# A two-layer graph network on one core: the second layer's picks read PSUM, its products use one bank, and sums wait for one group ahead

**Profile.** One profiled execution on the slowest core, in us unless ns is written; L12 is line 12 of the kernel. 1 busy time (PEld: TensorE's weight loads), 2 busy tenths in 40 slices (PEclk: granted clock), 3 DMA queues, 4 the chain that ended last, 5 costly groups with the idle time before them and its releaser, 6 DMA issues. The chain is left out here.

```text
span 1388.1 us, 35307 instructions
## 1 busy us (share of the span) xinstructions
PE 1204.0 (87%) x8474; PEld 982.9 (71%) x8474; DVE 1149.0 (83%) x4534; ACT 991.3 (71%) x3437; POOL 1029.0 (74%) x1327
## 2 busy tenths in 40 slices
PE   6886999976999898888899871899999999999997
PEld 3434777753766666666677651899888888999987
DVE  8997677785999999999989982589878878888887
ACT  6884777741778888888888872567776767776666
POOL 5776999977777777777777724777777777777770
PEclk9997999986999999999999985899999999999999
DMA  4004999954899999999999964255555555555553
GB/s 131 1 1 136 289 290 284 287 180 138 266 307 317 329 326 324 322 321 309 312 297 312 318 212 136 66 144 157 160 156 144 157 153 148 159 160 144 156 151 108
DMA packets 267869, 288.28 MB, mean 208 GB/s; under 512 B 27228, under 2 KB 179655, under 8 KB 267659
## 3 DMA queue, kind: packets, MB, share of 16 engines
q1 hardware_dynamic: 148490, 131.12, 31.4%
q10 hardware_dynamic: 94080, 102.99, 21.2%
q0 software_dynamic: 25088, 51.63, 15.0%
HBM read 182.66 MB, written 102.96 MB: 206 GB/s over the span
## 5 line engine op out<-in xcount | busy, mean ns | idle before, releaser
L1120 PEld LDWEIGHTS bank<-ring,pick 128*128 128x128 f32 x3344 | 404.0, 195 | 159.3 <-issue 158.5
L621 POOL DMA_INDIRECT ring<-table,src_use x392 | 392.2, 1001 | 155.2 <-issue 148.2
L1120 PE MATMUL bank<-ring,pick 128*128 x3344 | 430.5, 283 | 82.6 <-DMA ring<-table,src_use 33.1
L621 POOL DMA_INDIRECT gath<-table,src_use x392 | 382.4, 976 | 129.0 <-issue 120.5
L876 DVE TENSOR_TENSOR pick<-iota,rel 128x512 f32<-128x512 f32 x209 | 135.0, 690 | 115.4 <-PE bank L1120 108.4
L1346 ACT ACTIVATE agg<-bank,scales 128x128 f32<-128x128 f32 x392 | 112.1, 368 | 159.7 <-PE bank L1120 159.7
L647 POOL TENSOR_SCALAR h<-xb,rs,nb 128x128 f32<-128x128 f32 x392 | 171.5, 450 | 14.7 <-DVE nb L777 14.4
L1286 ACT ACTIVATE q<-ya,scales 128x128 f32<-128x128 f32 x392 | 125.3, 390 | 73.1 <-DVE scales L910 62.4
L1318 ACT ACTIVATE h<-x,bi,sc 128x128 f32<-128x128 f32 x392 | 161.3, 493 | 0.6 <-ACT h L1318 0.5
L1076 PE MATMUL bank<-w,hT 128*128 128x128 f32 x784 | 156.7, 282 | 1.8 <-DVE hT L995 1.0
L876 DVE TENSOR_TENSOR pick<-bank,rel 128x512 f32<-128x512 f32 x209 | 134.0, 686 | 23.6 <-issue 12.8
(11 more groups left out here) (134 smaller groups left out, 2178.4 us busy)
## 6 DMA issues: line engine op xcount, KB each, us to landing
xb<-in_x SPq DMA_DIRECT2D x196, 256.0 KB, 4.7
table<-ya ACTq DMA_DIRECT2D x98, 258.0 KB, 3.9
ya<-table SPq DMA_DIRECT2D x98, 258.0 KB, 4.6
edge<-in_edgeT SPq DMA_DIRECT2D x98, 256.0 KB
x_dram<-x ACTq DMA_DIRECT2D x98, 256.0 KB
table<-h ACTq DMA_DIRECT2D x98, 256.0 KB
xb<-x_dram SPq DMA_DIRECT2D x98, 256.0 KB
out<-x ACTq DMA_DIRECT2D x98, 256.0 KB
```

What stands on the lines that cost most here:

```text
L621: pool.indirect_dma_start(out=dst, out_offset=None, in_=table, in_offset=bass.IndirectOffsetOnAxis(ap=col, axis=0)).then_inc(landed, 16)
L1120: return mm(sums_out(layer, par, j), pick[:, par, k * T + j, :], ring_flat[:, k * w:][:, bass.ds(place[j], w)], start=k == 0 and j % in_ba ...
```

**Starting point.**

| what | us or share |
|---|---|
| time, median of 3 runs (lowest to highest) | 1392.33 (1387.72 to 1394.73) |
| the profiled execution's own time | 1389.91 |
| its span in the trace | 1388.1 |
| TensorE matmul busy in the span | 1204.0 (87%) |
| VectorE busy | 1149.0 (83%) |
| ScalarE busy | 991.3 (71%) |
| GpSimd busy | 1029.0 (74%) |
| 500 to 700 us (layer 0): GpSimd instructions; DMA share | 157; 1.00 |
| 1100 to 1300 us (layer 1): GpSimd instructions; DMA share | 154; 0.55 |
| 1300 to 1388 us (end of layer 1): GpSimd instructions | 44 |

**Task.**

```python
h = relu(layernorm(x))
# layer 0
transf = h @ W_node + b_node;  edg = edge_attr @ W_edge + b_edge
norm = rsqrt(send_deg)[src] * rsqrt(recv_deg)[dst]
msgs = norm[:, None] * relu(transf[src] + edg)
agg = segment_sum(msgs, dst, n) + relu(transf + root_emb) / recv_deg[:, None]
x = x + relu(agg)
# layer 1
h = relu(layernorm(x))
agg = segment_sum((h * norm1)[src], dst, n) * norm1
out = concatenate([h, agg], 1) @ weight + bias
x = x + out / sqrt(sum(out * out, axis=1))
```

**Modification.** REACH goes from 3 to 2, and with it LAG, the step of the sums in layer 0, from 4 to 3, and the bound AHEAD of the flag from 9 to 5. The sums of group n in both layers wait for the messages of group n + 1 in place of n + 2. The copy of the ring's first two places behind its end (`repeat_first`) falls one step later in layer 1, so the call before the loop goes away. Before layer 1, VectorE copies the `iota` row into bank 3, and layer 1's picks read it there. Bank 3 was the second bank of the products; these now have bank 2 alone, and the product of group n waits for the bias addition of group n - 1 in place of n - 2.

```diff
-REACH = 3
+REACH = 2
 LAG = REACH + 1
...
                     V.tensor_tensor(x1[:, slot, :, :],
-                                    bank[2 + slot % 2][:, :].rearrange("p (j f) -> p j f", f=D),
+                                    bank[2][:, :].rearrange("p (j f) -> p j f", f=D),
...
                     need(dve, S["o_seg"], n - 1)
-                    picks(n, third, slot % 2, iota[:, 0:P], S["o_pick"])
+                    picks(n, third, slot % 2, bank[3][:, 0:P], S["o_pick"])
...
+            link(V.tensor_copy(bank[3][:, 0:P], iota[:, 0:P]))
             rounds(dve, layer1_step, 7)
...
-                    need(pe, S["o_sum"], n - 1)
-                    affine(bank[2 + slot % 2], None, [(hT[:, slot % 2, :], w1[:, 0, :]),
+                    need(pe, S["o_sum"], n)
+                    affine(bank[2], None, [(hT[:, slot % 2, :], w1[:, 0, :]),
...
-            repeat_first(S["r_in0"], 64)
             rounds(act, layer1_step, 8)
```

**After the run.** Change in run time: -1.7%.

The changed kernel takes 1366.24 us (median of 4 runs, 1363.88 to 1368.84) against 1390.93 us for the kernel before on the same chip: a ratio of 0.9829, 95% interval 0.9808 to 0.9851. It is 24.7 us faster. The profiled executions differ by 21.1 us in span, 1388.1 against 1367.0 us; the one of the changed kernel took 1368.84 us and was the slowest of its four.

What follows compares the result with a forecast made beforehand. GpSimd's gathers were taken to bound layer 1; 1392 - 16 (picks) - 4.8 (layer 1's drain) - 4.5 (layer 0's drain) = about 1367 us. The range was 1350 to 1384 us at 8 in 10.

Steps and rivals of the forecast that it cites:

- GpSimd as the bound of layer 1: Layer 1: GpSimd's gathers and issue gaps fill the stretch and set the pace, 5.22 us per group of four.
- The picks as disturbers of GpSimd: Layer 1: a gather starting inside a pair of picks took 1.27 us, the next 0.95; PSUM-row picks might disturb no longer.
- The size of that term: Layer 1's gathers: return to about 0.95 us saves 20 us over 98 groups, counted as 16 because of TensorE's pace.
- The shorter reach: Both layers' drains: no change of pace while GpSimd bounds it; one group less, 4.5 us in layer 0, 4.8 in layer 1.
- covered and charged nothing: Layer 1's products on one bank: waiting for VectorE's addition is covered by its idle time, some 0.8 us per group.
- the saving at the end of layer 1: After layer 1's last gather: two sums remain in place of three, 4.8 us less.
- The way to end slower: Layer 1: VectorE's addition slips behind the sums, TensorE waits about 0.4 us a group, near 1420 us; slower by over 0.5%: 0.06.

**Why the prediction was right.**

**The main cause.** The kernel went from 1390.9 to 1366.2 us mainly because layer 1's picks (VectorE's comparisons that make the 0/1 matrices) no longer read two operands from SBUF. Such a pick held up a GpSimd gather that started while it ran, and GpSimd's gathers, issued one after the other, set the pace of layer 1. With the picks' row alone put back into SBUF the kernel took 1384.2 us: 18.0 of the 24.7 us were gone. The mean gather of layer 1 was 1,001 ns before, 955 after, and 1,002 with the row put back; 392 gathers at 46 ns less are 18.0 us. The rest came from the shorter reach, which lets the sums wait for one group of messages ahead in place of two: with the long reach alone put back the kernel took 1375.5 us, 9.3 us more. The two together are more than 24.7 us; part of the difference is what the single product bank costs at the end, as told below.

**GpSimd as the bound of layer 1: right.** The prediction read it from the busy time of the gathers and the gaps between their issues, which together fill a stretch. The stretch of layer 1's gathers shrank by 18.0 us when their busy time shrank by 17.9. TensorE's busy time is larger in that stretch (461.6 us before against GpSimd's 392.2 us), and so its share would have misled; what counts is that GpSimd's idle time was about 0.30 us between every two issues and never more than 0.4.

**The picks as disturbers of GpSimd: right.** The prediction took this from a 1.27 us gather inside a pair of picks beside 0.95 us ones. Over all of layer 1, 73 of 103 gathers that started under picks took 1.0 us or more before, and 1 of 103 after. The reverse held in layer 0, whose picks read PSUM: with their row put into SBUF 86 of 103 were that long, against none of 105. The Trainium skill, "SBUF — State Buffer", section "Who interferes with whom", says that a VectorE instruction with two SBUF inputs contends with a GpSimd instruction that reads SBUF, and one with at most one SBUF input (outside its 2-port modes) does not. These runs agree: in both layers the same pick delayed gathers with its row in SBUF, and not with its row in PSUM. The same section reports a probe in which `tensor_tensor` did not stall a DMA, and infers the reason: `tensor_tensor` takes only the shared read interface, and descriptor generation needs the write interface. For these gathers the measurement differs: the 73 long ones ran beside `tensor_tensor` picks. These gathers take their row numbers from SBUF (`src_use`); whether it is that read which waits was not tried.

**The size of that term: 16 us forecast, 18.0 measured.** The prediction took a gather to return from 1.00 to 0.95 us, 20 us in all from rounded means, and cut that to 16, since TensorE's own 4.9 to 5.0 us per group might become the bound. It did not: 493.6 us / 98 is 5.04 us per group, GpSimd's gathers and issue gaps still fill it, and the time between the gathers of that stretch is 119.2 us after against 119.4 before.

**The shorter reach: right for layer 0, too large for the end of layer 1.** The prediction gave it no part in the pace and one group less to drain in each layer, 4.5 and 4.8 us. With the reach alone put back to 3, layer 1's stretch was 493.6 us as with 2, so it has no part in the pace. The gap after layer 0's gathers shrank by 4.4 us (35.6 to 31.2). The end of layer 1 shrank by only 1.9 us (30.5 to 28.6). There the step that failed is that the single product bank, which makes each product wait for VectorE's addition of the group before, was called covered and charged nothing: the idle time of VectorE that covers it belongs to the steady stretch. After the last gather the chain shows product, addition of 0.70 us, product in line, and TensorE waits 0.9 us for that addition. With the reach of 2 alone and two product banks the end was 26.3 us, 4.2 us less than before and near the forecast; with one bank and picks from SBUF it was 27.5 us. With the long reach, too, the end was longer in the kernel with one bank and picks from PSUM, 32.0 against 30.5 us. The step from 27.5 to the 28.6 us of the change came when the picks read PSUM: nearly all of it is a stop of TensorE of 0.96 us before the first sum after the last gather, which the kernel with picks from SBUF does not have. What TensorE waited for there the profile does not name. All these ends are of one execution each.

**Luck in the number.** In the profiled executions the term of the picks came out 2.0 us larger than forecast and the saving at the end of layer 1 2.9 us smaller. The two misses nearly cancel, so a forecast of 1367 against a measured 1366.2 us is closer than its terms were.

**The way to end slower did not come.** It was that VectorE's addition slips behind the sums, so that TensorE waits 0.4 us a group, near 1420 us. In 350 us of layer 1's steady stretch the products waited for it 1.9 us in all.

**What is left unexplained** is small. The forecast terms sum to 25.3 us, the medians moved by 24.7 and the profiled spans by 21.1. The last two differ because the profiled execution of the changed kernel was 2.6 us above the median of its kernel, and that of the kernel before 1.0 us below. In the spans, 3.2 us are lost to a later start of layer 0's gathers (2.3 us), ahead of the changed steps, and to a stretch 0.9 us longer; the start lay between 308.8 and 310.3 us in the four experiments, so it scatters by itself.

**What to carry to other kernels.**

Where GpSimd issues indirect gathers back to back and VectorE does work on two SBUF operands beside them, compare the gather's mean with its shortest time: the excess times the count bounds the gain. Here it was 1,001 less 940 ns, 24 us over 392 gathers, of which 18 us were won. Moving the constant operand to PSUM brought that, though VectorE's instruction got hardly faster and GpSimd's share of the span is the smaller one. When a bank is taken away for it, ask what the wait costs in the drain as well as in the steady stretch.

**What the runs showed of the hardware that was not expected.**

Layer 0's DMA engines are 95% busy during its gathers, yet 20.2 us more of GpSimd gather time (383.4 to 403.6) made that stretch 19.9 us longer: a high DMA share was no proof of a DMA bound.

The delay has a fixed form. A pair of picks is two instructions, 1.29 us together. Of the 73 gathers of layer 1 that were held before the change, 72 ended either 0.20 to 0.23 us or 0.80 to 0.83 us after the end of a pick; with layer 0's picks reading SBUF all 86 did. So a held gather looks to wait for a pick to end, 0.2 or 0.8 us before its own end; what it does at these two points was not tried.

A gather that starts almost together with the picks can win. With layer 0's picks reading SBUF, a gather that began 0.10 us after a pair of picks took 1.41 us, while one that began 0.04 us after a pair took 0.95 us, and there the picks took 1.37 us in place of 1.29. In that kernel none of the 3 gathers that began up to 0.045 us into the picks was held, and all 18 that began 0.06 to 0.12 us into them were.

Not only picks do it. After the change 36 of the 39 layer-1 gathers of 1.0 us or more began while L1008 ran (`scalar_tensor_tensor` with two SBUF tensors of 128 columns), at about 1.04 us each. In layer 0 before the change, 28 of the 33 long gathers began under L944 (the same operation on 512 columns). Nearly all of these, too, end 0.81 to 0.83 us after an instruction of that line has ended. Under L930, the same operation with one of its two tensors in PSUM, none of the 76 layer-0 gathers that began there before the change took 1.0 us. The excess over 0.944 us sums to 9.1 us for the 28 gathers and 3.6 us for the 36. Whether it can be moved out of the way was not tried.
